# Closing the settled nodes of a sparse sum and of a graph convolution inside their last pairs and blocks

## The edit

In a sum, tiles 0 to 41 of `acc` are turned in the last pair, between its products (`EARLY`), and scaled, added and centred by VectorE there, in a buffer of their own (`W`). The turn is a plain transpose, and the mean is subtracted by VectorE (`centre`) where a matrix product (`center`) did it before. Tile groups 0 to 4 of 7 of a convolution are multiplied and closed one by one after the blocks 70 to 74 (`AHEAD`); for convolution 0 that includes relu and the cut into the second set of `pieces`. `xT` is cleared group by group. The first two blocks of adjacency of each convolution are loaded before the end of the stage ahead, and ScalarE casts the first block of convolution 1 before it copies the turned X.

```diff
 AFTER_SUM = [(0, 21), (21, 42), (42, NB)]
+SETTLED = NDB - 2
+EARLY = {1: (0, 1), 3: (2, 3), 5: (4, 5)}
+assert SETTLED * 2 * P - (NREC - 1) >= AFTER_SUM[1][1] * P
 AFTER_CONV = [(0, 16), (16, 32), (32, NB)]
+AHEAD = 5
+LASTQ = NRB // 4 - 1
 FAR = 1000000
+assert all(8 * P * (g + 1) <= P * (8 * g + 34) - (NREC - 1) and 8 * g + 34 <= 4 * LASTQ + g - 1 for g in range(AHEAD))
...
-        center = hidT[0:F, 0, :]
         VF = V[:, :, :].rearrange("p j f -> p (j f)")
         SQ = flats[:, :, :].rearrange("p a t -> p (a t)")[:, 0:NB * F].rearrange("p (j f) -> p j f", f=F)
+        W = space[:, 22600:22600 + NB * F].rearrange("p (j f) -> p j f", f=F)
...
-        pieces = space[:, at:at + 3 * NB * F // 2].bitcast(BF16).rearrange("p (k x) -> p k x", k=3); at += 3 * NB * F // 2
+        pieces = [space[:, a:a + 3 * NB * F // 2].bitcast(BF16).rearrange("p (k x) -> p k x", k=3) for a in (at, 22600)]; at += 3 * NB * F // 2
...
+            first_blocks(0)
             sp.wait_ge(x_ready, 2 * LAYERS + 3)
             sp.dma_start(x_d.rearrange("(j p) f -> p j f", p=P), X[:, :, :]).then_inc(x_stored, 16)
-            apply_loads(0)
+            next_blocks(0)
+            first_blocks(1)
             codes_in(1)
             sp.wait_ge(x_ready, 2 * LAYERS + 4)
             sp.wait_ge(x_stored, 16)
             sp.dma_start(V[:, :, :], x_d.rearrange("(j p) f -> p j f", p=P)).then_inc(x_back, 16)
-            apply_loads(1)
+            next_blocks(1)
...
-            pool.wait_ge(mm_psum, NMG)
-            nc.gpsimd.memset(xT[F:P, :], 0.0).then_inc(acc_zero, 1)
+            for g in range(NMG):
+                pool.wait_ge(mm_psum, g + 1)
+                clear = nc.gpsimd.memset(xT[F:P, 8 * g * P:8 * (g + 1) * P if g < NMG - 1 else NP + WIN], 0.0)
+            clear.then_inc(acc_zero, 1)
...
+                    if rows and k == 0:
+                        square(*AFTER_SUM[0], W)
...
             def after_sum(n):
 
+                for part in AFTER_SUM[1:]:
+                    square(*part, W)
                 for q, part in enumerate(AFTER_SUM):
-                    square(*part)
-                    if q:
-                        root(*AFTER_SUM[q - 1])
-                        if n == 0:
-                            cut_part(*AFTER_SUM[q - 1], part_done, len(PARTS) - 1 + q)
-                root(*AFTER_SUM[-1])
+                    root(*part)
+                    if n == 0 and q < len(AFTER_SUM) - 1:
+                        cut_part(0, *part, part_done, len(PARTS) + q)
                 if n == 0:
-                    cut_part(*AFTER_SUM[-1], x_ready, 2 * LAYERS + 3)
+                    cut_part(0, *AFTER_SUM[-1], x_ready, 2 * LAYERS + 3)
...
             for n in range(2):
-                for r in range(4):
+                for r in range(int(n), 4):
                     block_step(n, 0, r, r)
-                with act.Fori(1, NRB // 4) as q:
+                with act.Fori(1, LASTQ) as q:
                     for r in range(4):
                         block_step(n, q, r, 4)
+                for r in range(4):
+                    block_step(n, LASTQ, r, 4)
                 for r in range(2):
+                    if n == 0:
+                        cut_part(1, *group(r), kept, r + 1)
                     block_step(n, NRB // 4, r, 4)
                 if n == 0:
+                    for g in range(2, NMG):
+                        cut_part(1, *group(g), kept, g + 1)
+                    block_step(1, 0, 0, 0)
                     for g in range(NMG):
-                        lo, hi = 8 * g, min(8 * g + 8, NB)
-                        cut_part(lo, hi, kept, g + 1)
-                        copy_xt(lo, hi)
+                        copy_xt(*group(g))
                 else:
-                    for q, part in enumerate(AFTER_CONV):
-                        square(*part)
-                        if q:
-                            root(*AFTER_CONV[q - 1])
-                    root(*AFTER_CONV[-1])
+                    square(*AFTER_CONV[0])
+                    square(*AFTER_CONV[1])
+                    root(*AFTER_CONV[0])
+                    square(*AFTER_CONV[2])
+                    root(*AFTER_CONV[1])
+                    root(*AFTER_CONV[2])
...
-            def products(n):
...
+            def products(n, g):
+
+                if g < AHEAD:
+                    pe.wait_ge(merged, n * NRB + 8 * g + 34)
+                    bank = pb[6 + g % 2]
+                    if g >= 2:
+                        pe.wait_ge(mm_read, n * NMG + g - 1)
+                else:
+                    pe.wait_ge(merged, (n + 1) * NRB)
+                    bank = pb[g - AHEAD]
+                for j in range(8 * g, min(8 * g + 8, NB)):
+                    mm = nc.tensor.matmul(bank[:, (j - 8 * g) * F:(j - 8 * g + 1) * F], xT[:, j * P:(j + 1) * P], bothT[:, n, :], start=True, stop=True)
+                mm.then_inc(mm_psum, 1)
...
+                    if rows and k in EARLY:
+                        for g in EARLY[k]:
+                            acc_rows(n, g)
...
+            def acc_rows(n, g):
+
+                if g == 0:
+                    if n == 0:
+                        pe.wait_ge(adj_made, NDB * 2 * GU)
+                    pe.wait_ge(summed, n * NDB + SETTLED)
+                if g >= 6:
+                    pe.wait_ge(summed, (n + 1) * NDB)
+                    pe.wait_ge(at_read, n * (NB // 7) + g - 5)
+                for j in range(7):
+                    mm = nc.tensor.transpose(pb[g % 6][:, j * F:(j + 1) * F], acc[0:F, (7 * g + j) * P:(7 * g + j + 1) * P],
+                                             ident[0:F, 0:F])
+                mm.then_inc(at_psum, 1)
...
-                pair(n, NDB // 2, 1, unit=False)
+                pair(n, NDB // 2, 1, unit=False, rows=True)
                 pair(n, NDB // 2 + 1, 0, unit=False, mix=False)
+                acc_rows(n, NB // 7 - 1)
...
-                with pe.Fori(1, NRB // 4) as q:
+                with pe.Fori(1, LASTQ) as q:
                     for r in range(4):
                         block_step(n, q, r, 4 + r)
+                for r in range(4):
+                    block_step(n, LASTQ, r, 4 + r)
+                    products(n, r)
                 for r in range(3):
                     block_step(n, NRB // 4, r, 5, load=r < 2)
-
-            def acc_rows(n):
...
+                    if r == 0:
+                        products(n, 4)
+                for g in range(AHEAD, NMG):
+                    products(n, g)
+                if n == 0:
+                    pe.wait_ge(mm_read, AHEAD)
+                    for g in range(NMG):
+                        pe.wait_ge(kept, g + 1)
+                        turn(8 * g, min(8 * g + 8, NB), settle=g == NMG - 1)
...
+            def from_acc(n, lo, hi):
+
+                for g in range(lo // 7, hi // 7):
+                    a, b = 7 * g, 7 * g + 7
+                    dve.wait_ge(at_psum, n * (NB // 7) + g + 1)
+                    p = pb[g % 6][:, 0:7 * F].rearrange("p (j f) -> p j f", f=F)
+                    if n == 0:
+                        nc.vector.tensor_tensor(W[:, a:b, :], p, bc(small[:, 5, :], a, b), ALU.mult).then_inc(at_read, 1)
+                    else:
+                        nc.vector.tensor_tensor(W[:, a:b, :], p, X[:, a:b, :], ALU.add).then_inc(at_read, 1)
+                dve.wait_ge(at_read, n * (NB // 7) + hi // 7)
+                if n == 0:
+                    link(nc.vector.tensor_tensor(W[:, lo:hi, :], W[:, lo:hi, :], X[:, lo:hi, :], ALU.add))
+                centre(lo, hi, W)
+
             def weighted_sum(n):
 
                 twice(n)
                 bases = bases_of(NDB // 2)
                 pair(n, NDB // 2, 0, bases, more=False)
                 pair(n, NDB // 2, 1, bases, unit=False, more=False)
+                if n == 0:
+                    dve.wait_ge(sums_gathered, 16 * NB)
+                    link(nc.vector.tensor_scalar(small[:, 5, :], gath[:, :], LEAST, None, ALU.max))
+                    link(nc.vector.reciprocal(small[:, 5, :], small[:, 5, :]))
+                for part in AFTER_SUM[:2]:
+                    from_acc(n, *part)
                 bases = bases_of(NDB // 2 + 1, 2)
                 pair(n, NDB // 2 + 1, 0, bases, unit=False, mix=False)
                 dve.wait_ge(summed, (n + 1) * NDB)
+                from_acc(n, *AFTER_SUM[2])
+                for part in AFTER_SUM:
+                    scaled_part(*part, part_done, W)
...
-            def from_acc(n, scale):
...
                 dve.wait_ge(split_ready, n + 1)
-                dve.wait_ge(acc_zero, n + 2)
                 for r in range(4):
+                    if r == 3:
+                        dve.wait_ge(acc_zero, n + 2)
                     block_step(n, 0, r, r)
-                with dve.Fori(1, NRB // 4) as q:
+                with dve.Fori(1, LASTQ) as q:
                     for r in range(4):
                         block_step(n, q, r, 4)
+                for r in range(4):
```

(100 more changed lines are left out.)

53 lines of the change are left out of this document (7 added, 46 removed).

## The computation

```python
def _L1_gnn_ref(nfeat, src, dst, etype, head_w, head_b, tail_w, tail_b, rel_w):
    ...
    a = e_exp / denom[dst]
    return jax.ops.segment_sum(a[:, None] * nfeat[src], dst, num_segments=n)

def _L2_gnn_ref(x, edge_index, dropout, W1_root, W1_rel, b1, W2_root, W2_rel, b2):
    def _graph_conv(h, src, dst, n, W_root, W_rel, b):
        agg = jax.ops.segment_sum(h[src], dst, num_segments=n)
        return h @ W_root.T + agg @ W_rel.T + b
    h = jax.nn.relu(_graph_conv(x, src, dst, n, W1_root, W1_rel, b1))
    return jax.nn.relu(_graph_conv(h, src, dst, n, W2_root, W2_rel, b2))

def _L3_gnn_ref(x, edge_index, edge_weights):
    messages = x[src] * edge_weights[:, None]
    return jax.ops.segment_sum(messages, tgt, num_segments=x.shape[0])

x = _layernorm(x + _L0_gnn_ref(...), axis=-1)
x = _layernorm(x + _L1_gnn_ref(...), axis=-1)   # sum 0, "n = 0"
x = _layernorm(x + _L2_gnn_ref(...), axis=-1)   # convolutions 0 and 1
x = _layernorm(x + _L3_gnn_ref(...), axis=-1)   # sum 1, "n = 1"
```

## Baseline

| stretch, from the timeline of the kernel before | us |
|---|---|
| last product of the last pair of sum 0 (ends 2784.44) to the first block of convolution 0 (2836.41) | 52.0 |
| last block of convolution 0 (ends 3172.03) to the first block of convolution 1 (3222.10) | 50.1 |
| last block of convolution 1 (ends 3557.73) to the first product of sum 1 (3599.94) | 42.2 |
| last product of the last pair of sum 1 (ends 4591.87) to the end of the span | 38.9 |

### One profiled run, no edit

The page is one execution under the profiler, slowest core; times in us unless marked ns, Lnnn a source line. Parts: engine busy times, 40 slices in busy tenths (PEclk is TensorE's granted clock), DMA queues, the critical chain, the costliest instruction groups (busy, mean ns, idle before and its releaser), DMA issues.

```text
span 4630.8 us, 228185 instructions
## 1 busy us (share of the span) xinstructions
PE 3762.9 (81%) x103389; PEld 3194.5 (69%) x103389; DVE 3612.6 (78%) x4696; ACT 1883.0 (41%) x2467; POOL 1021.8 (22%) x827
## 2 busy tenths in 40 slices
PE   5631885948739589989999998997999899999998
PEld 4631784948729467777777777997998677767776
DVE  5974686786867799989999985555556999999996
ACT  5300102001010056656666664664664444444443
POOL 0565667652944172000000000000000000000000
PEclk8975695966958799999999998998998899999998
DMA  6743262632515311111111113553553000000000
GB/s 157 262 140 53 72 172 73 177 120 69 154 29 150 112 52 62 61 56 61 63 58 62 59 61 118 175 180 114 181 176 115 9 10 10 11 10 10 11 10 18
DMA packets 240264, 404.34 MB, mean 87 GB/s; under 512 B 110291, under 2 KB 167893, under 8 KB 239557
## 3 DMA queue, kind: packets, MB, share of 16 engines
q1 hardware_dynamic: 213960, 383.16, 26.7%
q0 software_dynamic: 25472, 10.79, 1.2%
q10 hardware_dynamic: 184, 0.08, 0.0%
HBM read 287.89 MB, written 110.03 MB: 86 GB/s over the span
## 4 chain that ended last, share of the span: by engine, by line
PE 70%; DVE 12%; issue 6%; POOL 4%; DMA 2%; ACT 1%; DVEq 0%; SPq 0%; ACTq 0%
PE psum L1204 19%; PE psum L1177 17%; PE psum L1244 13%; PE psum L1006 10%; PE psum L1165 3%; POOL heads_d L628 2%; POOL gath L636 2%; PE psum L960 1%; DVE space L1753 1%; PE psum L933 1%; PE psum L1253 1%; DVE V L1509 1%; DVE space L1524 1%; DVE small L1467 1%; PE psum L1192 1%
## 5 line engine op out<-in xcount | busy, mean ns | idle before, releaser
L819 ACT COPY space<-psum 128x784 f32<-128x784 f32 x1184 | 950.3, 819 | 687.6 <-PE psum L1177 684.5
L1177 PE MATMUL psum<-space 64*128 64x49 bf16 x56832 | 894.5, 184 | 151.1 <-issue 126.7
L1177 PEld LDWEIGHTS psum<-space 64*128 64x128 bf16 x56832 | 807.2, 94 | 286.6 <-issue 244.5
L1204 PE MATMUL psum<-space,X 128*64 128x256 f32 x7252 | 943.7, 389 | 14.0 <-issue 12.3
L1753 DVE TENSOR_TENSOR space<-space 128x2352 bf16<-128x2352 bf16 x592 | 813.0, 1373 | 0.0
L1006 PE MATMUL psum<-table,space 128*128 128x56 bf16 x24300 | 681.2, 189 | 113.7 <-DVE space L1389 75.2
L1006 PEld LDWEIGHTS psum<-table,space 128*128 128x128 fp8e4 x24300 | 668.0, 97 | 126.9 <-issue 120.4
L1745 DVE TENSOR_TENSOR space<-space,V 128x2048 bf16<-128x2048 bf16 x592 | 719.2, 1215 | 0.0
L1204 PEld LDWEIGHTS psum<-space,X 128*64 128x64 f32 x7252 | 530.8, 138 | 214.9 <-issue 31.8
L1244 PE MATMUL psum<-space 128*128 128x192 bf16 x7252 | 628.8, 247 | 22.8 <-ACT space L873 22.8
L1244 PEld LDWEIGHTS psum<-space 128*128 128x128 bf16 x7252 | 595.3, 98 | 48.7 <-issue 48.0
(11 more groups left out here) (288 smaller groups left out, 3093.9 us busy)
## 6 DMA issues: line engine op xcount, KB each, us to landing
space<-adj_d SPq DMA_DIRECT2D x148, 784.0 KB, 4.3
space<-onehots SPq DMA_DIRECT2D x240, 432.0 KB
adj_d<-space SPq DMA_DIRECT2D x222, 192.0 KB, 2.5
onehots<-space SPq DMA_DIRECT2D x60, 432.0 KB, 3.4
space<-digit_rows SPq DMA_DIRECT2D x60, 378.0 KB
adj_d<-space SPq DMA_DIRECT2D x74, 208.0 KB, 1.9
space<-cw_d SPq DMA_DIRECT2D x37, 160.0 KB, 2.2
cw_d<-space SPq DMA_DIRECT2D x4, 1184.0 KB, 13.1
```

Of the source, the lines that this page charges most:

```text
L819: nc.scalar.copy(A[:, h, :, b * P:(b + 1) * P].rearrange("p a (w s) -> p w a s", w=2)[:, :, :, c:c + UC], psum[:, 2 + 2 * (k % 2):4 + 2 * ...
L1177: mm = nc.tensor.matmul(psum[:, 2 + 2 * e + w, c * NB:(c + 1) * NB], ohlo[lo:hi, ring, col // 2, :, col % 2], ohw[lo:hi, ring, r, col // 2 ...
L1204: mm = nc.tensor.matmul(pb[6][half:half + F, 0:2 * P], X[:, a, :], A[:, 1 - h, a, :], start=(a < 2), stop=(a >= NB - 2))
```

## Timing with the edit

Faster: a run takes 1.1% less time than it did.

The changed kernel takes 4570.13 us (median of 6 runs, 4559.46 to 4586.95), the kernel before 4617.52 us beside it (4612.22 to 4631.93). The ratio is 0.9894, with a 95% interval of 0.987 to 0.9917: 47 us or 1.1% faster. The profiled execution has a span of 4560.1 us. (The early product groups stand behind the 69th to the 73rd block; the text ahead of the prediction counts them one too far.)

The account below looks back on a forecast made before the run. Bound by four handovers where TensorE mostly stands: saving serial work behind the last window, less work added to last pairs or blocks, gives about 10, 18, 7 and 10 us, 45 in sum; 4570 us predicted, range 4553 to 4592.

Parts of the forecast that it names:

- four handovers: Places where one engine waits for the next and TensorE mostly stands; savings there sum to 45 us.
- End of sum 0: Last pair of sum 0 to convolution 0: 42 of 49 tiles turned earlier, about 10 us saved.
- The transposes added to the last pair: Last pair of sum 0: about 5 us added, from 0.13 us for each transpose of double width.
- The rest of the closing: Behind the last window of sum 0: seven turns, one short part and three scalings, some 19 us.
- Between the convolutions: Last block of convolution 0 to first of convolution 1, 50.1 us before: about 18 us saved.
- The gap left behind the last block: Convolution 0: two small groups, their cut, one cast and thirteen ScalarE copies left, some 20 us.
- The price inside the blocks: Five product groups at 1.90 us between full blocks, stretched by VectorE's closing: 12 us added.
- Convolution 1 to sum 1: X ready 38.8 us after the last block's end before the change; about 7 us saved.
- The part moved ahead: Convolution 1: about 18 us go ahead of the last block, against 11 us added to the blocks.
- End of sum 1: As in sum 0, the last rows, at 4627.1 before, should come about 10 us earlier.
- The way to the other side: VectorE's closing and GpSimd's clearing stall last blocks and pairs, some 15 us per handover, about 4625 us; chance of slower 0.02.
- the early loads: Ahead of convolution 0: adjacency loads leave the chain, but ScalarE's copies and cast end simultaneously, so nothing more gained.

## Looking back

### Why the prediction was right

The forecast was 4570 us, 45 us saved at four handovers, for the reason that most of the closing of a sum or convolution can be done ahead of its last window. The time came out at 4570.13 us, 47 us below the kernel before, and in two later rounds of timing 49 and 57 us below.

**The cause.** What bounded the kernel there was serial work behind the last window, and the change takes it off. The four stretches around the handovers shrank from 874.2 to 821.2 us, by 53.0 us, and by 51.4 us between two more traces taken on one chip. Put back behind the last window, the work done ahead gives back 32 of these 53 us, in one trace each. With all products of a convolution put back behind its last block, 10.1 of the 21.0 us between the convolutions and 9.8 of the 11.2 us ahead of sum 1 were gone. With the sums turned and read behind their last window only, 5.5 of 8.7 us were gone at the end of sum 0 and 6.8 of 12.1 us at the end of sum 1. The other 21 us stay with what else the change does: earlier adjacency loads, clearing in pieces, the cheaper turn and a faster start of convolution 1. With the sums put back and the convolutions left changed, the kernel was 34 us faster than before.

**Luck in the number.** That the time met the forecast within 0.2 us is luck. The four forecasts missed their stretches by 1.3 to 4.2 us, three of them on the low side, in sum by 8 us. The saving of 47 us lies nearer to 45 than these 53 because the rest of the kernel scatters: single runs of the changed kernel on one chip differ by 27 to 34 us.

**End of sum 0: 10 us forecast, 8.7 measured.** The transposes added to the last pair were put at 5 us; the pair's products took 14.9 us instead of 11.4, so 3.5. The rest of the closing was put at 19 us and took 20.6. But VectorE's share, which fits beside TensorE at the end of sum 1, is larger here, with one more pass over the rows. It was busy until 2784.57 us and added the last window at 2785.87, though TensorE had it ready at 2782.90. A clearing by GpSimd then stretched a 0.17 us operation to 2.46 us. Neither was in the sum, and they cost 2.8 and 2.3 us. The start of convolution 0 followed the ready X 1.4 us sooner than before.

**Between the convolutions: 18 us forecast, 21.0 measured.** The gap left behind the last block was put at 20 us and is 20.4. The price inside the blocks was put at 12 us, on the ground that VectorE's closing would stretch them beyond TensorE's products. It is 9.1 us: five blocks at 6.33 us where the others take 4.51. TensorE alone sets that, 1.8 us per group of products, and VectorE fits in beside it. The forecast named the work ahead as the whole of it; about half of the gain has other causes. In the kernel before, the start of convolution 1 hung on an adjacency load that was issued only when all of X was cut: ScalarE stood for 14.8 us for it. With that load late and ScalarE's cast behind its copies as before, first block to first block took 371.7 us, with both early 364.7. Clearing in pieces is worth 4.4 us (369.1 us when cleared whole). These overlap with the work ahead and do not simply add.

**Convolution 1 to sum 1: 7 us forecast, 11.2 measured.** The part moved ahead was put at 18 us; the gap went from 39.1 to 21.3 us, 17.8. The blocks again grew by 9.1, not 11 us. The rest came from the start of the convolution, which was in no term. Before, TensorE had stood for 18.2 us and its granted clock was 0.50; the first two blocks took 10.8 us. Now it turns X until 0.35 us before the start, the clock is 1.00, and they take 8.26 us.

**End of sum 1: 10 us forecast, 12.1 measured.** The transposes cost 3.5 us again where 5 were allowed. Part of the gain does not need the earlier place: 49 plain transposes took 3.6 us here, where the products with the mean had taken 20.1. The forecast had counted the cheaper turn only as TensorE's time in the last pair. Doing all of it behind the window, with plain transposes and VectorE subtracting the mean, already brought 50.4 down to 45.0 us; no run separates the turn from the new order of VectorE's work. In a later trace of the changed kernel this stretch was 39.9 us instead of 38.3, at a lower clock in the last pair.

**The way to the other side** was that closing and clearing inside the last blocks would cost more than the tails lose, some 15 us per handover. The blocks grew by 9.1 us per convolution and the pairs by 3.5 us. The pieces of the clearing, 0.95 us each, left the period of 6.33 us as it was.

**Adjacency loads and sum 0.** The forecast said that the early loads give nothing ahead of convolution 0, because ScalarE ends at the same time. With late loads that stretch took 56.3 us in two traces, against 54.7 to 55.3 in six traces of kernels with early ones, so they gave between 1 and 1.6 us.

### What to carry to other kernels

Where windows come in order, count from the sizes which rows are final before the last one, and close them there; charge the bounding engine its own added time only (here 1.8 us per block), and look whether the others fit beside it. Once a stage starts earlier, look at what else was queued at its old start: here a cast that then waited for a late load cost 8.8 us, and a load of 1.6 MB that then stood ahead of the third block cost 7.3 us. Judge such a change by the stretches it touches, and by the whole time only with kernels timed on the same chip. The stretches repeated to 0.3 us in one second trace and differed by up to 2.3 us in others, where TensorE's granted clock was lower; the rest of the kernel differed by up to 40 us.

### What the runs showed of the hardware that was not expected

**GpSimd's clearing holds up some operations of VectorE and not others.** Beside a 5.43 us memset a cast of 1.76 us took 7.04, a relu of 0.43 us took 5.34, and a tensor_scalar of 0.17 us took 2.46. A reduction and tensor_tensors that ran beside it took their usual 0.62 us. The Trainium skill, page "SBUF — State Buffer", section "Who interferes with whom", says that copy, cast and tensor_scalar can, in their two-port modes, take the port pair shared with GpSimd, that whoever comes second is fully blocked, that reductions on this chip never contend, and that tensor_tensor contends only with GpSimd's reads. By that rule the traces agree, operation by operation: the two short operations that were blocked ended within 0.3 us of the end of the memset, and the long cast 1.61 us behind it.

**The clock at a stage's start depends on what TensorE did just before.** With 18.2, 9.07 and 7.61 us of waiting before it, the first two blocks of a convolution took 10.80, 10.84 and 10.91 us; with transposes until 0.35 us before, 8.26 us. Plain transposes were enough for it: with the adjacency loads late, TensorE stood for 22.0 us, then did nothing but transposes, and the clock came up during them, from 0.50 before 3196 us to 1.00 after 3197 us; the two blocks behind took 8.26 us again. Granted clock in the kernel before (first fence), after (second) and with late loads (third), by windows. The first number after a window is its length; the column PEclk, named in the first line, is the clock:

```profile
core 0: us, PE busy (x) PEld busy (x) DVE busy (x) ACT busy (x) POOL busy (x), PEclk, DMA share, GB/s
3203.90:3222.00 18.10, 0.04 (x1) 0.00 (x0) 5.73 (x12) 3.22 (x3) 5.42 (x1) 0.50 0.64 177
3222.10:3232.90 10.80, 10.80 (x99) 10.38 (x100) 3.03 (x5) 5.41 (x2) 0.00 (x0) 0.75 0.45 150
```

```profile
3181.00:3185.20 4.20, 3.03 (x23) 1.93 (x21) 4.20 (x3) 3.50 (x8) 1.10 (x1) 1.00 1.13 221
3185.20:3193.40 8.20, 8.19 (x98) 8.03 (x98) 2.79 (x5) 5.58 (x2) 0.00 (x0) 1.00 0.60 204
```

```profile
3176.00:3192.00 16.00, 0.00 (x0) 0.00 (x0) 3.94 (x6) 3.45 (x3) 5.42 (x1) 0.50 0.74 201
3192.00:3198.70 6.70, 6.46 (x32) 4.23 (x32) 0.41 (x2) 4.48 (x9) 0.00 (x0) 0.63 0.34 122
3198.70:3200.70 2.00, 1.39 (x9) 0.83 (x9) 0.00 (x0) 1.81 (x5) 0.00 (x0) 1.00 0.00 0
```

A clock of 0.50 is 1.2 GHz and one of 1.00 is 2.4 GHz; these traces hold no third value, and what lies between is the mean of a window with both. The Trainium skill, page "TensorE: Matmul & The Clock Gate", section "What's actually happening", gives these two states, the lower one after idleness. The traces agree: 0.50 after the waits, 1.00 under steady work.

**Unchanged code varied more than the change saved in any one place.** The body of sum 1 took 959.2 to 985.3 us in fourteen traces, where the largest of the four savings is 21.0 us.
